# Linear attention, then a mixture of experts: decayed values in four buffers three chunks ahead, and half of the first output projection inside the last chunks

## The edit

The decayed values get four buffers in place of two, and GpSimd writes vd(n+3) where it wrote vd(n+1); three are written ahead of the steps. The loads of output tiles 0 to 3 move from behind the last store to behind the stores of chunks 52 to 55. In the steps 64 to 67, which project no queries, TensorE does the first two of the four column parts of row block 0, eight matmuls a step, into the two banks that the query projections have left (4 and 5), and VectorE reads them there. Parts 2 and 3 of that row block stay behind the steps and wait for the last output copy (`ac_o`). The first load of the shared expert's weights also waits for the last state product, as it writes over two of the new buffers.

```diff
--- before.py
+++ after.py
@@ -155,7 +155,7 @@
     qdc = [at(f"qdc{i}", (16 + 4 * i) * K, 512, F32) for i in range(2)]
     dgm = [at(f"dgm{i}", (18 + 4 * i) * K, 512, F32) for i in range(2)]
     sT = [at(f"sT{i}", (24 + i) * K, 512) for i in range(2)]
-    vd = [at(f"vd{i}", (26 + i) * K, 512) for i in range(2)]
+    vd = [at(f"vd{i}", (26 + i if i < 2 else 195 + i) * K, 512) for i in range(4)]
     ost = [at(f"ost{i}", (28 + i) * K, 512) for i in range(4)]
     q_b = [at(f"q_b{i}", (176 + 4 * i) * K, 2048) for i in range(2)]
     qh_b = [at(f"qh_b{i}", (152 + 4 * i) * K, 2048) for i in range(2)]
@@ -377,6 +377,20 @@
             if 1 <= i <= 16:
                 state(i - 1)
 
+        def oproj_first(part):
+
+            q, h0 = part // 2, 8 * (part % 2)
+            if part == 0:
+                t.wait_ge(s_ol[0], 16)
+            if h0 == 0:
+                t.wait_ge(s_wo[q], 16)
+                t.wait_ge(dv_t, 2 * (63 + q))
+            for h in range(h0, h0 + 8):
+                m = t.matmul(pb[4 + q][:, :], o_t[0][:, h * 128:(h + 1) * 128],
+                             wo[q][:, h * 512:(h + 1) * 512], start=h == 0, stop=h == 15)
+            if h0:
+                m.then_inc(pe_op, 1)
+
 
         t.wait_ge(s_cst, CST)
         for s in range(69):
@@ -399,7 +413,7 @@
                     if nupd(n) > 0:
                         t.wait_ge(dv_u, nupd(n))
                     t.matmul(pb[7][:, :], k_tm[:, tt * 512 + g * 128:tt * 512 + (g + 1) * 128],
-                             vd[n % 2][:, :], start=True, stop=True).then_inc(pe_d, 1)
+                             vd[n % 4][:, :], start=True, stop=True).then_inc(pe_d, 1)
             if s < 64:
                 b, hh = s // 4, s % 4
                 h = 4 * (b // 4) + hh
@@ -424,6 +438,8 @@
                         m = t.transpose(pbh[6][:, c * 128:(c + 1) * 128], k_tm[:, o:o + 128],
                                         ident[:, :])
                     m.then_inc(pe_kt, 1)
+            if 64 <= s < 68:
+                oproj_first(s - 64)
             if n >= 0:
                 t.wait_ge(dv_m, n + 1)
                 if n >= 2:
@@ -446,10 +462,7 @@
                 t.wait_ge(s_ol[i % 4], 16 * (i // 4 + 1))
             if i == 0:
                 t.wait_ge(s_wo[q], 16)
-                if q < 2:
-                    t.wait_ge(dv_m, 64)
-                elif q == 2:
-                    t.wait_ge(ac_o, 64)
+                t.wait_ge(ac_o, 64)
             else:
                 t.wait_ge(dv_pr, 4 * (i - 1) + q + 1)
             for h in range(16):
@@ -462,7 +475,7 @@
             if i >= 1:
                 t.wait_ge(ac_xt, 2 * (i - 1) + f + 1)
             else:
-                t.wait_ge(dv_t, 128)
+                t.wait_ge(dv_pr, f + 1)
             for c in range(8):
                 dc = 8 * f + c
                 m = t.transpose(pbh[4 + f][:, c * 128:(c + 1) * 128],
@@ -484,9 +497,9 @@
             m.then_inc(pe_lg, 1)
 
         for i in range(16):
-            oproj(i, 0)
-            oproj(i, 1)
             if i >= 1:
+                oproj(i, 0)
+                oproj(i, 1)
                 xtrans(i - 1, 0)
             oproj(i, 2)
             if i >= 1:
@@ -767,7 +780,8 @@
                 v.wait_ge(ac_x1, i - 1)
             for q in range(4):
                 v.wait_ge(pe_op, 4 * i + q + 1)
-                v.tensor_tensor(pre[r][:, q * 512:(q + 1) * 512], pb[q][:, :],
+                bank = 4 + q if i == 0 and q < 2 else q
+                v.tensor_tensor(pre[r][:, q * 512:(q + 1) * 512], pb[bank][:, :],
                                 xres[r][:, q * 512:(q + 1) * 512], ALU.add).then_inc(dv_pr, 1)
                 v.wait_ge(dv_pr, 4 * i + q + 1)
                 v.bn_stats(st6[r][:, q * 6:(q + 1) * 6],
@@ -1105,20 +1119,22 @@
             if tt == 15:
                 g.engine_nop().then_inc(po_vd, 1)
                 return
-            if n >= 2:
-                g.wait_ge(pe_d, nupd(n - 2) + (1 if (n - 2) % 16 != 15 else 0))
-            g.tensor_tensor(ap(vd[n % 2], 512, 0, [[128, 4], [1, 128]]),
+            if n >= 4:
+                g.wait_ge(pe_d, nupd(n - 4) + (1 if (n - 4) % 16 != 15 else 0))
+            g.tensor_tensor(ap(vd[n % 4], 512, 0, [[128, 4], [1, 128]]),
                             ap(v_tm, 8192, tt * 512 + gq * 128, [[0, 4], [1, 128]]),
                             ap(kdec, HQ, 4 * gq, [[1, 4], [0, 128]]),
                             ALU.mult).then_inc(po_vd, 1)
 
         g.wait_ge(ac_v, 32)
         g.wait_ge(s_cst, CST)
-        vdec(0)
+
+        for n in range(3):
+            vdec(n)
         for s in range(69):
             n = s - 5
-            if 1 <= n + 1 < 64:
-                vdec(n + 1)
+            if 3 <= n + 3 < 64:
+                vdec(n + 3)
             if s < 64:
                 b, hh = s // 4, s % 4
                 gq = b // 4
@@ -1150,6 +1166,7 @@
                             ).then_inc(s_sg[c % 6], 16)
 
         g.wait_ge(dv_t, 128)
+        g.wait_ge(pe_d, 60)
         sg_load(0)
         g.wait_ge(dv_pr, 64)
         g.wait_ge(ac_x1, 16)
@@ -1236,7 +1253,7 @@
             if i >= 4:
                 y.wait_ge(pe_op, 4 * (i - 3))
             else:
-                y.wait_ge(pe_q, 64)
+                y.wait_ge(pe_q, 48)
             y.dma_start(o_t[i % 4][:, :], o_s.ap()[i, :, :]).then_inc(s_ol[i % 4], 16)
 
         for n in range(64):
@@ -1248,8 +1265,8 @@
                 y.wait_ge(dv_m, n + 1)
                 y.wait_ge(po_q, n + 1)
                 gt_load(n // 16 + 2)
-        for i in range(4):
-            o_load(i)
+            if 52 <= n < 56:
+                o_load(n - 52)
 
         def xr_load(i):
             if i >= 2:
```

## What the kernel has to compute

```python
# x: (4, 4096, 2048); 16 query heads, 4 key/value heads of 128; chunks of any size give the same sum
q = rope(x @ wq.T); k = rope(x @ wk.T); v = x @ wv.T
def step(kv, (qi, ki, vi)):                        # one chunk of one head, lam = slope of the head
    scores  = (qi @ ki.T) * diag                   # exp(-lam * (i - j)), zero above the diagonal
    o_intra = scores @ vi
    o_inter = (qi * q_dec) @ kv
    kv = blk * kv + (ki * k_dec).T @ vi            # the decay is put on v in the kernel
    return kv, o_intra + o_inter
x = layernorm(x + concat_heads(o) @ wo.T)
# then: one expert of eight for each token (gate, up, down), a shared expert, residual
x = layernorm(x + experts(x) + shared(x))
```

## Baseline

| what | value |
| --- | --- |
| time, median of 3 (lowest to highest) | 3172.94 us (2941.57 to 3182.29) |
| the profiled execution's own time | 2939.38 us |
| its span on the slowest core | 2937.8 us |
| PE busy | 2658.2 us (90%) |
| VectorE, ScalarE, GpSimd busy | 24%, 18%, 15% |
| query projections, line 412 | 1002 recorded matmuls, 231.2 us |
| output projection, line 456 | 995 recorded matmuls, 228.0 us, from 622.6 to 864.4 us |
| granted TensorE clock, 600 to 620 us and 620 to 630 us | 0.50, 0.66 |
| load of one `wo` part, issue to landing | 16.5 us |

### Profiler output for the unedited kernel

The page is one execution under the profiler, slowest core; times in us unless marked ns, Lnnn a source line. Parts: engine busy times, 40 slices in busy tenths (PEclk is TensorE's granted clock), DMA queues, the critical chain, the costliest instruction groups (busy, mean ns, idle before and its releaser), DMA issues.

```text
span 2937.8 us, 53236 instructions; the slowest of 8 cores (2922.4 to 2937.8 us)
## 1 busy us (share of the span) xinstructions
PE 2658.2 (90%) x16663; PEld 1574.8 (54%) x16814; DVE 714.6 (24%) x1472; ACT 527.1 (18%) x899; POOL 427.8 (15%) x644
## 2 busy tenths in 40 slices
PE   5999889869999999999999999999975988876998
PEld 2444444434544444446676677676754666664443
DVE  2533666634442111110000000000000000000665
ACT  0011444424441000001111111111110101100111
POOL 1001444410000010111121121111110111100100
PEclk9999999979999999999999999999997999988999
DMA  9922221565544334359999999999999999999653
GB/s 154 166 58 44 54 64 34 102 158 173 179 130 94 77 82 98 82 104 168 174 175 172 173 175 173 171 174 175 172 218 193 170 174 175 172 179 206 201 172 129
DMA packets 150190, 421.79 MB, mean 144 GB/s; under 512 B 15168, under 2 KB 68800, under 8 KB 142912
## 3 DMA queue, kind: packets, MB, share of 16 engines
q0 software_dynamic: 74304, 284.75, 58.0%
q1 hardware_dynamic: 75648, 133.63, 14.5%
HBM read 608.90 MB, written 73.70 MB: 232 GB/s over the span
## 4 chain that ended last, share of the span: by engine, by line
PE 63%; DMA 22%; SPq 4%; issue 3%; DVE 3%; POOL 2%; ACT 2%; another core or an unknown queue 1%; DVEq 0%; ACTq 0%; POOLq 0%
PE pb L590 18%; DMA ch<-eg 15%; PE pb L514 15%; PE pb L456 8%; PE pb L645 7%; PE pb L412 4%; SPq L1328 4%; PE pb L360 4%; PE pb L362 3%; DMA y_s<-yst 3%; DMA xw<-xw 1%; DMA hsb<-hs_s 1%; DMA hT<-he_s 1%; POOL vd L1110 1%
## 5 line engine op out<-in xcount | busy, mean ns | idle before, releaser
L590 PE MATMUL pb<-ch,xsT 128*128 x5888 | 786.8, 277 | 60.0 <-DVE hb L917 35.5
L590 PEld LDWEIGHTS pb<-ch,xsT 128*128 128x128 bf16 x5888 | 574.3, 98 | 255.6 <-issue 112.8
L590 PE MATMUL pb<-ch,hT 128*128 x2944 | 395.9, 280 | 97.5 <-ACT yst L1068 51.8
L514 PE MATMUL pb<-x1T,sgw 128*128 128x512 bf16 x1999 | 446.0, 379 | 3.3 <-DVE pre L770 0.7
L590 PEld LDWEIGHTS pb<-ch,hT 128*128 128x128 bf16 x2944 | 291.3, 99 | 201.6 <-issue 127.3
L514 PEld LDWEIGHTS pb<-x1T,sgw 128*128 128x128 bf16 x2048 | 198.1, 98 | 230.4 <-issue 0.7
L917 DVE TENSOR_TENSOR hb<-sge,pb 128x256 bf16<-128x256 f32 x192 | 67.4, 405 | 792.2 <-ACT sge L1050 791.8
L456 PE MATMUL pb<-wo,o_t 128*128 128x512 bf16 x995 | 228.0, 381 | 17.0 <-DMA o_t<-o_s 15.5
L1196 POOL DMA_DIRECT2D ch<-eg x256 | 135.6, 532 | 729.2 <-PE pb L590 650.9
L412 PE MATMUL pb<-xT,wq 128*128 128x512 bf16 x1002 | 231.2, 381 | 3.8 <-POOL vd L1110 2.3
L645 PE MATMUL pb<-dw,hsb 128*128 128x512 bf16 x941 | 206.4, 379 | 1.0
(11 more groups left out here) (137 smaller groups left out, 1912.0 us busy)
## 6 DMA issues: line engine op xcount, KB each, us to landing
ch<-eg POOLq DMA_DIRECT2D x256, 512.0 KB, 36.2
ch<-ed POOLq DMA_DIRECT2D x128, 512.0 KB, 30.2
xres<-xt SPq DMA_DIRECT2D x16, 1024.0 KB, 7.4
out<-outb SPq DMA_DIRECT2D x16, 1024.0 KB, 5.2
y_s<-yst SPq DMA_DIRECT2D x88, 128.0 KB, 25.2
he_s<-hst SPq DMA_DIRECT2D x75, 128.0 KB, 9.6
hT<-he_s SPq DMA_DIRECT2D x5, 1920.0 KB, 24.1
xw<-xw POOLq DMA_DIRECT2D x16, 512.0 KB, 15.7
```

The costliest lines, as they stand in the source:

```text
L514: m = t.matmul(pb[2 * r + m2][:, :], sgw[(2 * f + m2) % 6][:, dc * 128:(dc + 1) * 128], x1T[tb][:, dc * 512:(dc + 1) * 512], start=dc == 0 ...
L590: m = t.matmul(pb[i // 2][:, o:o + 256], lhs(w, k), ch[c % 24][:, bass.ds(vs[i], 256)], start=k == 0 and i % 2 == 0, stop=k == 15, skip_gr ...
```

## A guess before measuring

Until the expert stage TensorE, working in order, was taken as the bound. Savings of 27 + 13 = 40 us off the profiled 2939.4 us gave about 2900 us; predicted 2902 us, range 2886 to 2924.

## Measured

Change in run time: -1.3%.

The changed kernel takes 2903.05 us (median of 4, 2900.21 to 3180.65). Its ratio to the kernel before is 0.9867, with a 95% interval of 0.9845 to 0.989, so 39 us less.

What follows compares the result with a forecast made beforehand.

Steps and rivals of the forecast that it cites:

- first term: Chunk steps: 25 to 29 of the 29.1 us that TensorE waits for the decayed values come back.
- second term: Behind the last chunk, up to row block 1 of the output projection: 13 to 14 us more saved.
- reserve: Chunk steps: part of the 29.1 us saved may return as TensorE's waits for VectorE.
- stays: Behind the last chunk: ScalarE's last output copy still waits 7.7 us for a store, to about 614.5 us.
- asked for at once and now alone: Residual tile before row block 1: loaded without delay or competing loads, it should land by about 625 us.
- The wrong reason: Last steps: 32 of row block 0's 64 matmuls run there in existing gaps, as output tiles load four stores earlier.
- The sum: Whole kernel: 27 + 13 = 40 us off the profiled execution's 2939.4 us, about 2900 us.
- The strongest way to the other side: Last chunks: earlier loads slow stores and output weights, projection blocks TensorE's queue, vd waits return for VectorE; near 2950 us.

## Afterwards

### Why the prediction was right in its first term and wrong in its second and in one of its reasons

**The main cause.** The kernel is 39 us faster mainly because GpSimd now writes the decayed values ahead of the step that needs them. With this part alone the kernel took 2911.25 us in place of 2940.91, and the steps with query projections 288.3 us in place of 317.4 (means over the eight cores); TensorE's 29.1 us of waiting for those values fell to zero. Four buffers with the values written at the old place took 2939.86 us and left 27.9 us of waiting. So it is the place in GpSimd's list that counted: the values came behind the scaling of the rotated queries, for which GpSimd stood idle 2.9 us a step on average, though they don't depend on it.

**The first term, 25 to 29 us from those waits, was right, at its upper end.** It was taken from TensorE's waits for the decayed values, 26.8 and 2.3 us, and 29.0 us came as a mean over the cores; on the slowest it was 30.5, a little over the range. The prediction kept a reserve for waits that would return for VectorE, and it wasn't needed: with the values alone written earlier, TensorE waited 8.2 us for masked scores, where it was 7.5. GpSimd had the idle time to write the values sooner, and what TensorE needs next was ready.

**The second term, 13 to 14 us behind the last chunk, was too large: 10.3 us came as a mean over the cores, 8.5 on the slowest.** The prediction followed the right chain: a store frees the buffer of the last output copy, behind the copy the residual is loaded, and its addition frees the bank for row block 1. Two steps of it failed. The first is that the wait of the last copy for a store "stays". The prediction put the copy 7.5 us behind the last chunk, from the trace of before, where it ended 7.0 us behind it. In the changed kernel it ended 9.8 us behind, since the store took 17.9 us to land in place of 16.2 and was issued only 8.8 us ahead of the end of the last chunk, in place of 9.9. That store lands within 1.0 us of the last 2 MB part of the output weights on every core of every profile, so its date goes with that load and not with TensorE's work; that this load is the cause is not shown by experiment. The second is the residual, "asked for at once and now alone": it took the 10.3 us that were reckoned, but beside two loads of the shared expert's weights, issued at 573.4 and 574.0 us, which took 16.0 and 19.4 us. With these held back it took 7.6 us. Together with the late copy that put row block 1 at 21.6 us behind the last chunk, where the forecast, 13 to 14 us off its start of before at 639 us, means 18 to 19. Then row block 1 also ran partly at half clock, which the prediction had left out: its first 31 matmuls took 8.75 us, and at full clock 31 x 0.216 = 6.7 us.

**The wrong reason: "32 of the 64 matmuls of the first row block run inside the last steps, in gaps that exist already".** They do run there, and it is worth nothing. With those matmuls put back behind the steps and only the loads left early, the kernel took 2902.85 us, against 2903.05 us. The chain to row block 1 runs over a store, a copy, another load and an addition for 21.6 us, and 64 matmuls at 0.216 us are 13.8 us. Whoever takes work out from in front of such a wait makes the wait longer: TensorE waited 9.9 us for the copy with the matmuls moved and 1.6 us with them put back. All of the 10 us is due to the early loads of the output tiles, which the last store had held back. Before, TensorE stood 15.5 us for a tile and began 64 matmuls at 622.6 us; with the tile there it can do them while the residual is on its way.

**What sets the start of row block 1 now is the DMA engines' load.** Holding back the first load of the shared expert's weights, which TensorE first reads at 827.7 us, let the store that the last copy waits for land in 16.3 us in place of 17.9, the three stores behind it in 9.6 to 14.6 us in place of 18.0 to 20.3, and the residual in 7.6 us in place of 10.3; row block 1 started 17.6 us behind the last chunk in place of 21.6, and the kernel took 2895.99 us. The load comes from GpSimd's queue and the stores and the residual from SyncE's. The Trainium skill, "DMA: Bandwidth & Descriptors", section "Queues, rings and completion order", says that each DMA engine takes turns between the queue rows it has work for, a packet at a time. A short store that shares the engines in this way lands later while a long load of another queue runs, and the trace agrees with its 17.9 and 16.3 us, though no run here tells this way of sharing from another.

**The base.** The sum was taken off the profiled execution, 2939.4 us, with no word on the listed median of 3172.94 us, and this is a third step that failed. Against the listed median, 2902 us means 8.5% less, which no term of the sum carries: the sum spoke of 40 us, 1.3%, and 1.3% is what came, off 2941 us. The profiled execution was the right base for it, and the text should have said why the two differ and that its time was to be read against about 2940 us.

**The nearness of 2902 to 2903.05 us is partly luck.** The first term came 2 us larger than the 27 that were put into the sum, the second 3 smaller, and 2 us were lost in later stages. Those 2 us, 2068.2 against 2066.2 us as a mean over the cores, are of the size by which the profiled executions differ (2065.5 to 2068.2 us in all seven kernels), and no cause is claimed for them.

**The strongest way to the other side** came about in its first half alone. It was that the earlier loads slow the stores and the output weights, and that TensorE's queue is then held in the last chunks, to end near 2950 us. The loads were issued between 536 and 550 us, and the stores of chunks 55 to 58 took 17.2, 14.2, 9.1 and 5.4 us as means over the cores, where they took 14.3, 9.9, 4.8 and 2.0 with the decayed values alone written earlier. For one of these stores ScalarE waited 3.1 to 4.4 us in the last chunks on four of the eight cores. But TensorE didn't: all its waits between 180 and 577 us come to 4.3 us on the slowest core, and the parts of the projection found their weights and tile landed.

### What to carry to other kernels

Where a fast engine waits for a slow one that is itself idle, look at what stands ahead in the slow engine's list: writing the independent product earlier gave back the whole of 29 us, and more buffers alone nothing. Before moving work into gaps, follow the chain behind it to its end: if loads and copies set the next start, as for 21.6 us here, the moved work only lengthens the wait. Large loads that nobody needs yet belong behind the small stores and loads that the chain waits for; one wait ahead of the first shared weights was worth 4.6 us between the last query projection and the shared expert. And a median over a window can hold other instructions in the one kernel than in the other: compare the one store that the chain waits for.

### What the runs showed of the hardware

Where TensorE's work sits decides which part of it runs at half clock. With eight matmuls more in each of four of the last steps, the granted clock was 0.93 from 570 to 580 us and 0.50 from 580 to 590 us; with them put back, it was 0.67 and then 1.00:

```profile
570.00:580.00 10.00, 5.89 (x35) 2.81 (x34) 3.67 (x11) 2.78 (x6) 1.12 (x2) 0.93 0.96 152
580.00:590.00 10.00, 2.86 (x7) 1.18 (x9) 0.00 (x0) 0.58 (x1) 0.00 (x0) 0.50 0.96 152
```

```profile
570.00:580.00 10.00, 7.33 (x30) 2.96 (x28) 3.83 (x11) 3.31 (x6) 1.12 (x2) 0.67 0.85 140
580.00:590.00 10.00, 8.37 (x40) 3.66 (x39) 0.00 (x0) 0.59 (x1) 0.00 (x0) 1.00 0.99 159
```

The columns are the stretch and its length, the busy time of PE, its weight loads, DVE, ACT and POOL with their instructions, and then the granted clock (0.50 is 1.2 GHz, 1.00 is 2.4 GHz), the DMA share and GB/s; the first pair is the changed kernel, the second the one with the matmuls put back. What followed the short pauses was unexpected, and the traces don't show why. With the matmuls put back, TensorE paused 1.6 us and the next 32 matmuls took 7.07 us, then 3.7 us and the next 32 took 9.95 us; in the changed kernel it paused 2.0 us and the next 31 took 8.75 us, with a granted clock of 0.50 from 600 to 602 us and 1.00 from 604 us on. In the kernel with the shared weights held back, 64 matmuls ran in a row here, and the granted clock was 0.98 from 590 to 600 us and 1.00 from 600 to 610 us. That may be why its output projection gained a little more than the 4.0 us by which row block 1 started sooner.

A store of 128 KB lands late behind a long load of another queue. In the kernel before, one issued at 593.2 us, with no such load under way, took 2.3 us; the next was issued at 597.2 us, 1.1 us behind a 2 MB part of the output weights, and took 16.2 us, nearly as long as that part, which took 16.7.
